# Stores and loads of the gradient stage issued for each lane of a unit

### What does this kernel compute?

```python
def _L0_conv_ref(x, W):
    xf = jnp.fft.rfft2(x, axes=(1, 2))
    low = xf[:, :modes, :modes, :]
    out_low = jnp.einsum('bxyc,xycd->bxyd', low, W.astype(xf.dtype))
    out_f = jnp.pad(out_low, ...)
    return jnp.fft.irfft2(out_f, s=(h, w), axes=(1, 2))

def _L1_conv_ref(x):
    # Sobel kernels / 4, depthwise
    pooled = _avg_pool3_same(x)
    grad_x = _depthwise3(pooled, kx)
    grad_y = _depthwise3(pooled, ky)
    return jnp.sqrt(grad_x * grad_x + grad_y * grad_y + EPSILON)

def _gn(v, G=16, eps=1e-5):
    # mean and variance over height, width and the 2 channels of a group
    ...

x = x + _L0_conv_ref(_gn(x), L0_conv_W)
x = x + _L1_conv_ref(_gn(x))
```

### What was edited?

SyncE waits for each lane's result and stores that lane (4 stores of 28 rows x 4,160 bytes, where before a unit had 4 stores of 28 rows x 16,640 bytes). The loads are cut by lanes as well: the load of lane 0 of a new unit is issued two steps after the last lane of the slot's old unit was stored, once all stores from the slot have landed, and lanes 1 to 3 follow one step apart. The first five units are still loaded whole, ahead of the stage. The update still waits, at lane 0, for all lanes of its unit. The bytes moved and the computation are the same.

```diff
--- before.py
+++ after.py
@@ -683,7 +683,7 @@
 
 def gradient_pass(nc, sb, ps, sem, x_tiles, x_strip, out, out_top, out_strip, t, x_in):
 
-    LAG_HI, LAG_GRAD, LAG_MAG = 4, 5, 7
+    LAG_HI, LAG_GRAD, LAG_MAG, LAG_LOAD = 4, 5, 7, 2
     LAG_SQ = (LAG_GRAD, LAG_GRAD + 1)
     PARTS = 3
     HALF_COLS = HALF * GROUP * UP
@@ -727,7 +727,7 @@
 
         def stores(unit):
 
-            return 16 * sum(PH * (2 if u < FULL and u % TILES == 0 else 1) for u in range(unit % XSLOTS, unit + 1, XSLOTS))
+            return 16 * sum(PH * (LANES + (u < FULL and u % TILES == 0)) for u in range(unit % XSLOTS, unit + 1, XSLOTS))
 
         def lanes_of(unit):
 
@@ -736,30 +736,39 @@
         with nc.Block() as block:
             @block.sync
             def _(sp):
-                for unit in range(UNITS):
-                    sp.wait_ge(out_done, (unit + 1) * LANES)
+                def store(s):
+                    sp.wait_ge(out_done, s.number + 1)
+                    if s.strip:
+                        sp.dma_start(out_strip, xb[:, s.slot, 0].rearrange("p b c u -> p (b c u)")).then_inc(x_out[s.slot], 16)
+                        return
+                    for e in range(PH):
+                        rows, cols = slice(e * ROWS + 2, e * ROWS + 2 + VALID), slice(s.lane * SUBS * SPAN, (s.lane + 1) * SUBS * SPAN)
+                        sp.dma_start(out[s.unit, e][:, cols], xb[rows, s.slot, s.lane].rearrange("p b c u -> p (b c u)")
+                                     ).then_inc(x_out[s.slot], 16)
+                    if s.lane == LANES - 1 and s.unit < FULL and s.unit % TILES == 0:
+                        for e in range(PH):
+                            sp.dma_start(out_top[s.unit // TILES, e].rearrange("h (l v) -> h l v", l=LANES),
+                                         xb[e * ROWS:e * ROWS + 2, s.slot, :, 0].rearrange("p l c u -> p l (c u)")
+                                         ).then_inc(x_out[s.slot], 16)
+
+                def load(unit, lane):
                     slot = unit % XSLOTS
-                    for e in range(PH):
-                        rows = slice(e * ROWS + 2, e * ROWS + 2 + VALID)
-                        sp.dma_start(out[unit, e], xb[rows, slot].rearrange("p l b c u -> p (l b c u)")).then_inc(x_out[slot], 16)
-                        if unit < FULL and unit % TILES == 0:
-                            sp.dma_start(out_top[unit // TILES, e].rearrange("h (l v) -> h l v", l=LANES),
-                                         xb[e * ROWS:e * ROWS + 2, slot, :, 0].rearrange("p l c u -> p l (c u)")
-                                         ).then_inc(x_out[slot], 16)
-                    after = unit + XSLOTS
-                    if after > UNITS:
-                        continue
-
-                    sp.wait_ge(x_out[slot], stores(unit))
-                    if after < UNITS:
-                        sp.dma_start(xb[:, slot].rearrange("p l b c u -> p (l b c u)"), x_tiles[after]).then_inc(x_in[slot], 16)
-                    else:
+                    if lane == 0:
+                        sp.wait_ge(x_out[slot], stores(unit - XSLOTS))
+                    if unit < UNITS:
+                        sp.dma_start(xb[:, slot, lane].rearrange("p b c u -> p (b c u)"),
+                                     x_tiles[unit][:, lane * SUBS * SPAN:(lane + 1) * SUBS * SPAN]).then_inc(x_in[slot], 16)
+                    elif lane == 0:
                         sp.dma_start(xb[:, slot, 0].rearrange("p b c u -> p (b c u)"), x_strip).then_inc(x_in[slot], 16)
-                sp.wait_ge(out_done, len(steps))
-                slot = UNITS % XSLOTS
-                sp.dma_start(out_strip, xb[:, slot, 0].rearrange("p b c u -> p (b c u)")).then_inc(x_out[slot], 16)
+
+                for n in range(len(steps) + LAG_LOAD):
+                    if n < len(steps):
+                        store(steps[n])
+                    done = n - LAG_LOAD
+                    if done >= LANES - 1 and XSLOTS + (done + 1) // LANES - 1 <= UNITS:
+                        load(XSLOTS + (done + 1) // LANES - 1, (done + 1) % LANES)
                 for u in range(UNITS - XSLOTS, UNITS):
-                    sp.wait_ge(x_out[u % XSLOTS], stores(u) + (16 if u % XSLOTS == slot else 0))
+                    sp.wait_ge(x_out[u % XSLOTS], stores(u) + (16 if u % XSLOTS == UNITS % XSLOTS else 0))
 
             @block.gpsimd
             def _(pool):
@@ -903,7 +912,8 @@
                 def add_y(s):
                     if s.lane == 0:
 
-                        dve.wait_ge(x_in[s.slot], 16 * (s.unit // XSLOTS + 1))
+                        late = max(0, min(s.unit, UNITS - 1) - s.slot) // XSLOTS
+                        dve.wait_ge(x_in[s.slot], 16 * (1 + LANES * late + (s.unit == UNITS)))
                     dve.wait_ge(y_done, s.number + 1)
                     for subs, g in s.pieces:
                         last = V.scalar_tensor_tensor(inner(s, subs), in_psum(yps, subs), scale_of("y_unscale", s, subs, g),
```

### What does the profiler show before the change?

How to read it: one execution, slowest core, us unless ns; L and a number is a source line. 1 busy time by engine, 2 the same in 40 slices (tenths; PEclk the granted TensorE clock), 3 DMA queues, 4 the chain that set the end, 5 groups by cost and what they waited for, 6 DMA issues and landing times.

```text
span 584.0 us, 18712 instructions; the slowest of 8 cores (577.5 to 584.0 us)
## 1 busy us (share of the span) xinstructions
PE 481.5 (82%) x8396; PEld 272.6 (47%) x8396; DVE 412.1 (71%) x525; ACT 348.8 (60%) x387; POOL 194.7 (33%) x163
## 2 busy tenths in 40 slices
PE   0485799996537659999988999989989899999960
PEld 0121233333326436655565655766546665556430
DVE  0663699663367836888876888868868778888751
ACT  0010112114246614989986899879869779999780
POOL 1300000000000003556553565555545545556460
PEclk9875778887656758999998999999989999999995
DMA  8999999980994000068876477666765857753156
GB/s 211 327 262 291 316 318 313 308 290 19 302 348 171 0 1 3 3 154 255 254 226 221 121 235 239 202 196 221 239 206 146 266 178 206 191 155 93 47 130 164
DMA packets 15951, 114.26 MB, mean 196 GB/s; under 512 B 2048, under 2 KB 2304, under 8 KB 11296
## 3 DMA queue, kind: packets, MB, share of 16 engines
q1 hardware_dynamic: 15520, 112.41, 63.7%
q0 software_dynamic: 352, 0.66, 0.3%
HBM read 78.85 MB, written 34.21 MB: 194 GB/s over the span
## 4 chain that ended last, share of the span: by engine, by line
PE 56%; DVE 6%; issue 3%; ACT 2%; POOL 0%; DVEq 0%; ACTq 0%; POOLq 0%
PE gps L835 42%; PE yps L813 13%; DVE gt L941 3%; DVE xb L909 1%; ACT mps L879 1%; PE yps L798 1%; DVE xb L935 1%; ACT phi L864 1%; ACT sq L873 0%; POOL ssum L770 0%; PE yps L785 0%; PE gps L785 0%; DVE plo L928 0%; DVE xb L917 0%; ACT gt L884 0%
## 5 line engine op out<-in xcount | busy, mean ns | idle before, releaser
L770 POOL TENSOR_TENSOR ssum<-sq 128x512 f32<-128x512 f32 x146 | 187.5, 1286 | 211.8 <-ACT sq L873 209.2
L873 ACT ACTIVATE sq<-gps 128x1024 f32<-128x1024 f32 x146 | 148.4, 1020 | 55.5 <-PE gps L835 55.0
L835 PE MATMUL gps<-phi,hmat 128*32 128x512 f16 (+1 forms) x2592 | 160.7, 365 | 5.5 <-issue 3.0
L835 PE MATMUL gps<-plo,hmat 128*32 128x512 f16 (+1 forms) x2592 | 159.7, 361 | 6.4 <-issue 6.4
L909 DVE SCALAR_TENSOR_TENSOR xb<-yps,y_unscale,xb 128x1024 f32<-128x1024 f32 (+1 forms) x80 | 93.5, 1177 | 65.9 <-PE yps L813 65.9
L385 DVE BATCH_NORM_STATS2 bn<-xb 128x6 f32<-128x512 f32 x128 | 77.3, 679 | 49.0 <-DMA xb<-x_rows 49.0
L338 PE MATMUL zps<-xb,fh_t 128*64 128x512 f32 x256 | 78.7, 764 | 34.4 <-DMA xb<-x_rows 27.2
L835 PEld LDWEIGHTS gps<-plo,hmat 128*32 128x32 f16 x2592 | 73.6, 97 | 65.1 <-issue 9.8
L928 DVE SCALAR_TENSOR_TENSOR plo<-xb,lift,phi 128x1040 f16<-128x1040 f32 (+1 forms) x80 | 99.2, 1248 | 4.0 <-ACT phi L864 3.9
L813 PE MATMUL yps<-gt,eh_t 128*32 128x256 f16 x2432 | 87.5, 286 | 13.0 <-DVE xb L909 5.7
L835 PEld LDWEIGHTS gps<-phi,hmat 128*32 128x32 f16 x2592 | 72.3, 98 | 49.7 <-issue 6.1
(11 more groups left out here) (116 smaller groups left out, 193.3 us busy)
## 6 DMA issues: line engine op xcount, KB each, us to landing
xb<-x_tiles SPq DMA_DIRECT2D x18, 2080.0 KB, 9.4
xb<-x_rows SPq DMA_DIRECT2D x16, 2048.0 KB, 20.4
out_units<-xb SPq DMA_DIRECT2D x72, 455.0 KB
wt_t<-w_dram SPq DMA_DIRECT2D x2, 2048.0 KB, 25.9
hm_raw<-hm_dram SPq DMA_DIRECT2D x1, 768.0 KB, 6.4
xb<-x_strip SPq DMA_DIRECT2D x1, 520.0 KB, 3.8
out_strip<-xb SPq DMA_DIRECT2D x1, 520.0 KB
eh_t<-eh_dram SPq DMA_DIRECT2D x1, 352.0 KB, 6.8
```

The lines of the kernel that those rows point to most:

```text
L770: nc.gpsimd.tensor_tensor(ssum[:, s.two, half * HALF_COLS:(half + 1) * HALF_COLS], sq[half][:, 0], sq[half][:, 1], ALU.add).then_inc(sum_d ...
L835: last = T.matmul(gps[half][cols, d, subs.start * GROUP * UP:subs.stop * GROUP * UP], hmat[:, v, d, near, cols], src.rearrange("p b c u -> ...
L873: A.activation(sq[half][:], gps[half][:], ACT.Square).then_inc(sq_done, 1)
```

### How long did it take before?

| | us |
|---|---|
| median of 3 runs | 595.74 |
| lowest and highest | 588.01, 605.11 |
| profiled execution, its own time | 586.42 |
| span of its slowest core (core 3) | 584.0 |
| spans of the 8 cores | 577.5 to 584.0 |
| busy: PE, DVE, ACT, POOL | 481.5, 412.1, 348.8, 194.7 |

### What did the forecast say?

The prediction took TensorE to set the pace where the change acts, at 4.35 us a step. With nothing gained in the middle and the tail 7 us shorter, out of 595.7, it predicted 588.5 us, between 579 and 596.

### Did it help?

The kernel now needs 4.2% less time.

The changed kernel took 565.29 us (median of 4 runs, 562.42 to 568.54) against 591.88 us for the kernel before, timed beside it (4 runs, 586.95 to 605.11). The ratio is 0.958, 95% interval 0.949 to 0.968.

The account below looks back on a forecast made before the run.

Parts of the forecast that it names:

- So nothing is gained or lost in the middle: Middle of the gradient stage: the change was to gain or lose nothing there, 0 us.
- the pace of TensorE: Steady gradient stage: TensorE sets the pace, 0.87 us inverse transform plus 3.48 us gradient matmuls, 4.35 us a step.
- loads that land in time: Gradient stage: loads in quarters end later, but still some three steps (13 us) early.
- The tail: End of the kernel, behind the last result: falls from 11.5 to 4.5 us, 7 us less.
- the strip's store: End of the kernel: 0.52 MB, sized by its 3.8 us load; with a lane's store still draining, 4.5 us.
- SyncE's queue: Each step's four stores and one load: 6.2 us against 4.35 at median issue, 725 us; slower by over 2%: 0.08.

### Why was the prediction wrong?

The forecast was 588.5 us, within 2% of before (its own sum, 595.7 less 7, gives 588.7). Measured were 565.3 us, a ratio of 0.958.

**The main cause, which the forecast lacked.** In the kernel before, TensorE stood still in the gradient stage because blocks of its own instructions (256 each, fetched by DMA on a queue of their own) came late: 77 stalls on eight cores, all at multiples of 256 instructions from each other, each ending 1.2 to 1.6 us after a 16,384-byte packet of the instruction queue. They cost 12.3 us a core. Data transfers make the blocks late. With the middle stores and loads left out there was no such stall, and the steady part of the stage, from the first to the last update of a full unit, took 313.5 us instead of 331.1. Stores and loads by lane left 18 stalls (1.6 us a core) and a steady part of 315.3 us, 15.8 us shorter.

**"So nothing is gained or lost in the middle"** is the step that failed. It put the middle of the gradient stage at 0 us, and the runs showed 15.8 us less there. It argued from the pace of TensorE (4.35 us a step) and from loads that land in time. Both are true: VectorE waits for TensorE and not for a load, before and after. But the step took TensorE's pace for a limit of its arithmetic, and asked of DMA only whether data came in time. The idle times for which the profile names no releaser ("issue") stood in the waits of the kernel before, 9.4 and 2.0 us on TensorE and 15.9 us on its weight loads. The forecast gave them no term.

**Which part of the change did it.** Cut in quarters but issued at the old moments, the transfers gave a steady part of 320.3 us: 10.8 of the 15.8 us come with the smaller transfers, with packets of 4,160 instead of 16,640 bytes, and 5.0 us with spreading them over the steps. Stores by lane with whole loads gave 323.6 us, whole stores with loads by lane 333.8 us. So the stores have to be cut first, and only then are cut loads worth something. What the traces show of the late block is that its packet starts late: a median of 1.7 and at most 6.1 us after TensorE entered the block before it, against 1.1 and 3.9 us in the changed kernel and 0.0 and 1.7 us without the middle's transfers, while the packet itself takes about 1.0 us in all three. What it waits for behind the data was not seen, and no run separates the size of the packets from the size of the transfers and the pace of their issue. The Trainium skill, "DMA: Bandwidth & Descriptors", section "Queues, rings and completion order", says that each DMA engine takes its queues in turn, a whole packet at a time, a packet there being several descriptors. By that rule a block waits longer behind larger packets. The run with cut transfers at the old moments agrees in the sum (stalls 5.5 against 13.0 us), though it held a single stall of 3.1 us and a start 4.9 us late. One packet of the trace's own records, a row of 16,640 bytes, took 0.6 to 2.7 us in the kernel before, so a start 6.1 us late is more than one such row.

**The clock.** Between 240 us and the last full unit the eight cores of before had 13 stretches of 3.4 us at a granted clock of 0.5, each at the end of a stall of 1.99 to 2.59 us. The median core had two of them, which is 3.4 us of work lost (2 x 3.4 x 0.5). The changed kernel had none there. About 2 us of the 15.8 (15.8 - 10.4 - 3.4) stay unassigned.

**The tail, the time from the last result to the end: right in mechanism, its gain slightly too small.** It was said that the four large stores of the last unit start only after its last lane, and that a tail of 11.5 us would fall to 4.5. It fell to 3.1 us on the median core. The term mis-sized is the strip's store, taken from a load of 3.8 us plus a lane draining; its issue took 0.36 us and all had landed 3.1 us after the last result. With the last unit alone stored by lane the kernel took 581.98 us, ratio 0.987, with the same 3.1 us.

**SyncE's queue** was named as the way to slower, at 6.2 us for a step if each store's issue took 1.46 us, and judged unlikely. That was right: the median issue of a lane's store is 0.39 us, four of them 1.6 us, in a step of 4.35 us.

### What carries over to other kernels?

Idle time of TensorE put down to "issue" deserves a count: number all of its instructions, semaphore waits among them, and if the gaps lie a multiple of 256 apart and end 1 to 2 us after a packet of the instruction queue, as here, the program's own code is late, and every large transfer is suspect though no data is ever waited for. Look first where the engine runs through its instructions fastest: this kernel does 192 matmuls and weight loads in 4.35 us in most steps, and where a block of 256 instructions lasts only 4.3 to 4.6 us most of the stalls lie. The DMA engines are busy for 66% of the time beside it; cutting rows of 16,640 bytes into rows of 4,160 removed most of the gaps, with no bytes saved. At the end of a kernel, store each piece as it is ready, so that only the last one is behind the last result.

### What did the runs show of the hardware that was not expected?

- Data transfers delay the loading of TensorE's instructions: 77 late blocks on eight cores with transfers of 455 and 2,080 KB, 33 with the same bytes cut in quarters, 18 when they were spread as well, none without them. The instruction packet itself takes about 1.0 us in every case; it starts later, by up to 6.1 us after the entry into the block before in the kernel before, 3.9 us after the change and 1.7 us without the middle's transfers.
- Of 18 standstills of 1.97 to 2.59 us in the kernel before, 13 had 3.4 us at half the clock at their end, and no other low stretch occurred between 240 us and the last full unit. With only the last unit stored by lane, eight stalls of 2.06 to 3.15 us had none.
- Whole stores with loads by lane (333.8 us) were no better than both whole (331.1 us), while with cut stores the same cut of the loads brought 8.3 us. Why the two do not add is open.
- No cost of the smaller packets showed here: packets of 4,160 instead of 16,640 bytes moved 204 instead of 197 GB/s from 240 to 530 us, and the median issue of a store on SyncE fell from 1.46 us (455 KB) to 0.39 us (114 KB).
